# Group norm and banded attention on eight cores: the last 48 statistics tiles turned by TensorE

## The chip, the cores and the metric

The program runs on all 8 cores of one Trainium2 chip. Each core has a tensor engine (TensorE, PE in the rows), a vector engine (VectorE, DVE), a scalar engine (ScalarE, ACT), GpSimd (POOL) and a sync engine (SyncE, SP), which here issues all transfers. Operands lie in SBUF, 128 partitions wide; TensorE writes to PSUM, whose eight banks hold 512 float32 values in each partition. The time of a run is the device time of the slowest core in microseconds (us). All arithmetic is float32, or the float32r form of it in the large products.

## The reference

The input x has the shape (2, 128, 256, 256): 2 images, 128 rows, 256 positions in a row, 256 channels.

```python
g = v.reshape(B_, H_, W_, 32, 8)                 # _gn: 32 groups of 8 channels
m = jnp.mean(g, axis=(1, 2, 4), keepdims=True)   # over a whole image and the group's channels
s = jnp.var(g, axis=(1, 2, 4), keepdims=True)
xn = ((g - m) / jnp.sqrt(s + 1e-5)).reshape(v.shape)
qkv = xn.reshape(256, 256, 256) @ w_in.T + b_in  # then 4 heads of 64
scores = q @ k.T / 8, kept where |i - j| <= 16   # along a row of 256 positions
y = (softmax(scores) @ v) @ w_out.T + b_out
return x + y
```

The mean and the variance of a group are taken over all rows of an image. So no row can be normalised before all of its image has been read.

## The kernel before, in words

**Who has what.** Four cores share an image. Each computes the output of its own 32 rows (`x_own`), and reads the other 96 rows (`x_rest`) for the statistics alone: 64 and 192 tiles of 128 tokens, 33.5 MB for each core.

**First stage, statistics.** The tokens come in units: two units of 32 tiles of the core's own rows, five of 32 tiles of the others' rows, and a tail of two units of 16. The last of these is cut into two pieces by channels (128 channels each), so there are ten pieces. A unit of 32 tiles is 4 MB. They land in `stat_ring`, a ring of three slots of 32 tiles each; `load_stat` (line 303) issues the transfers in order on SyncE, and waits ahead of each for the work on the unit that had its place. The weights' transfers stand behind them on SyncE.

Of a unit every group of 8 channels is one `bn_stats` of VectorE (`take_stats`, line 840): it reads, in each partition, 8 neighbouring channels of all the unit's tiles there (256 values in a unit of 32 tiles, 128 in one of 16) and leaves counts, means and summed squares in `lane_stat`. ScalarE takes some groups of the units that are not the core's own (`HELP`: 8 of 32, or 6 of 16): two activations for each group, Identity and Square, with a summing output (`sum_stats`, line 630). GpSimd subtracts the first unit's mean from VectorE's means and squares the difference (`deviations`, lines 807 and 811). TensorE adds all of these over the partitions by products with constant matrices into a PSUM bank `ps_sums` (`meet_stats`, from line 384): three products for a unit. The last piece's difference and square are VectorE's own (`finish`, lines 854 and 858). Ahead of the last products TensorE makes fillers, products of 512 columns whose result nobody reads (`keep_warm`, 8 and 2 by `WARM_BEFORE`, 4 more behind).

While the first two units come, TensorE turns them (`turn_own`, line 371: 4 transposes of 128x128 into one PSUM bank), and ScalarE copies the banks to `x_raw`, which holds the core's own rows by channel.

**Hand-over.** `finish` then runs on VectorE: it multiplies `ps_sums` by a mask that keeps each channel's own group (line 862, `sum_parts`), reduces that (line 866, `sums`), derives mean, variance and the root of it (the root itself on ScalarE), and writes `w_hi`, the first third of the input weights times the inverse deviation (line 879). ScalarE subtracts the mean from the first pair and writes the other two thirds of `w_hi` (line 649). `project_first` is the first product on TensorE that needs them.

**Second stage, pairs of rows.** For each of 16 pairs TensorE projects q, k and v (three products for each term: the factors are split into a high and a low part), makes the scores and the weighted sums and projects the output. VectorE, ScalarE and GpSimd mask, take exponents, divide and add. The order in every engine's queue is written out by hand, with semaphores between the engines. The change touches nothing in this stage.

## Time and profile before

| | us |
|---|---|
| median of 3 runs | 379.91 |
| lowest and highest run | 378.68 and 380.76 |
| profiled execution, its own time | 379.34 |
| its span on the slowest core (core 5), which the rows below are of | 377.7 |
| spans of all eight cores | 373.5 to 377.7 |
| busy on core 5: TensorE, VectorE, ScalarE, GpSimd | 294.1, 275.1, 205.8, 139.0 |

The span is the time from a core's first to its last instruction. The profiled execution's own time is 1.6 us above the span of its slowest core. Start times in the rows are counted from the span's start. A row of a timeline gives start, duration, engine, line, operation, and what is written and read; "x24" says that it merges 24 instructions, and the bracket behind it says how long the engine sat idle ahead of it and what ended that. The rows of the chain of waits follow the work that ended last back to what released it.

### The profile page before, as it was taken

To read this page: it belongs to the slowest core of one execution; us is meant where nothing else is said; L and a number is where in the kernel's file an instruction comes from. 1 tells how busy PE (TensorE), PEld (TensorE's weight loads), DVE (VectorE), ACT (ScalarE), POOL (GpSimd) and SP (SyncE) were. 2 spreads that over 40 slices of the span, in tenths; PEclk is the share of its full clock that TensorE was granted. 3 is DMA by queue.
4 is the path that set the end of the run, shared out by engine and by line. 5 is a ranking of instruction groups with operands and counts; after the bars stand their busy time and mean duration, and the time that the engine had idled before them with its cause. 6 is when DMAs were issued, how large, how long until landed. Compare 5 with 4: busy or idle time off the path is not lost.

```text
span 377.7 us, 10797 instructions; the slowest of 8 cores (373.5 to 377.7 us)
## 1 busy us (share of the span) xinstructions
PE 294.1 (78%) x4259; PEld 249.6 (66%) x4259; DVE 275.1 (73%) x524; ACT 205.8 (54%) x443; POOL 139.0 (37%) x104
## 2 busy tenths in 40 slices
PE   0086711111178999999999999999999999999984
PEld 0074511111166778988988889888898888988874
DVE  0197658745988898878687686876968768697782
ACT  0099999745978447346173461734626436254340
POOL 1000010000023997926639266293562835520011
PEclk9999965555559999999999999999999999999989
DMA  7999999999971210404214033030330303303014
GB/s 213 324 336 363 339 344 344 348 333 323 281 202 41 74 58 2 113 2 113 82 35 113 2 114 98 19 114 11 103 108 9 114 22 93 109 8 114 3 57 113
DMA packets 25426, 52.80 MB, mean 140 GB/s; under 512 B 928, under 2 KB 22176, under 8 KB 24608
## 3 DMA queue, kind: packets, MB, share of 16 engines
q1 hardware_dynamic: 25376, 52.12, 44.0%
q8 instruction: 34, 0.56, 0.6%
q14 instruction: 16, 0.13, 0.2%
HBM read 43.72 MB, written 8.39 MB: 138 GB/s over the span
## 4 chain that ended last, share of the span: by engine, by line
PE 64%; DMA 12%; issue 11%; ACT 7%; DVE 5%; DVEq 0%; SPq 0%; ACTq 0%
PE ring L354 42%; PE ps_y L354 12%; PE ps_o L354 8%; DMA stat_ring<-in_x_rest 7%; DMA unit_mine<-in_unit 4%; ACT ring L630 4%; PE ring L371 2%; ACT x_raw L614 2%; DVE prob L1005 1%; DVE x_raw L990 1%; DVE total L1001 1%; ACT prob L678 0%; DVE peak L936 0%; DVE wo_lo L1037 0%; DVE score L931 0%
## 5 line engine op out<-in xcount | busy, mean ns | idle before, releaser
L354 PE MATMUL ring<-xT,w_hi 128*128 128x512 f32 x384 | 123.1, 403 | 1.7 <-DVE w_hi L879 0.8
L840 DVE BATCH_NORM_STATS2 lane_stat<-stat_ring 128x6 f32<-128x256 f32 (+1 forms) x236 | 70.8, 390 | 40.3 <-DMA stat_ring<-in_x_rest 20.3
L354 PEld LDWEIGHTS ring<-xT,w_hi 128*128 128x128 f32 x384 | 69.5, 188 | 23.4 <-issue 8.2
L354 PE MATMUL ring<-xT,w_lo 128*128 128x512 f32 x192 | 74.6, 394 | 0.0
L797 POOL TENSOR_TENSOR xT<-x_centred,xT 128x1024 fp32r<-128x1024 f32 x15 | 36.4, 2427 | 79.9 <-ACT xT L640 79.3
L695 ACT ACTIVATE oT<-ps_o 128x1024 fp32r<-128x1024 f32 x15 | 15.4, 1027 | 81.3 <-PE ps_o L354 80.0
L793 POOL TENSOR_SCALAR x_centred<-x_raw,neg_mean 128x512 f32<-128x512 f32 x30 | 54.1, 1815 | 6.6 <-DVE xT L902 6.6
L630 ACT ACTIVATE ring<-stat_ring,minus_first 128x256 f32<-128x256 f32 (+1 forms) x104 | 45.1, 434 | 12.0 <-DMA stat_ring<-in_x_rest 11.8
L784 POOL TENSOR_TENSOR x_raw<-x_raw,b_out 128x1024 f32<-128x1024 f32 x16 | 37.9, 2368 | 35.8 <-DVE probT L1012 32.4
L354 PE MATMUL ps_y<-wo_hi,oT 128*128 128x256 f32 x256 | 49.7, 287 | 1.0 <-DVE x_raw L990 1.0
L666 ACT ACTIVATE q_apart<-ring,bq 64x512 f32<-64x512 f32 x62 | 42.1, 681 | 1.7 <-PE ring L354 1.0
L354 PEld LDWEIGHTS ps_y<-wo_hi,oT 128*128 128x128 f32 x256 | 41.6, 194 | 2.0 <-issue 1.3
L354 PEld LDWEIGHTS ring<-xT,w_lo 128*128 128x128 f32 x192 | 36.0, 188 | 9.1 <-issue 0.3
L371 PE MATMUL ring<-unit_mine,stat_ring 128*128 128x128 f32 x128 | 20.9, 302 | 25.4 <-DMA unit_mine<-in_unit 18.3
L354 PE MATMUL ps_o<-lane_sum,share_one 128*128 128x16 f32 (+2 forms) x16 | 4.3, 346 | 46.4 <-ACT ring L630 46.4
L807 POOL TENSOR_TENSOR lane_moved<-lane_stat,first_mean 128x48 f32<-128x48 f32 (+3 forms) x9 | 2.6, 285 | 101.6 <-DVE lane_stat L840 54.0
L354 PE MATMUL ps_y<-wo_lo,oT 128*128 128x256 f32 x128 | 36.5, 285 | 0.0
L371 PEld LDWEIGHTS ring<-unit_mine,stat_ring 128*128 128x128 f32 x128 | 15.6, 155 | 30.5 <-issue 30.4
L640 ACT ACTIVATE xT<-x_raw,neg_mean 128x512 fp32r<-128x512 f32 x32 | 21.4, 716 | 25.8 <-PE ring L354 25.8
L354 PEld LDWEIGHTS ps_o<-lane_sum,share_one 128*128 128x128 f32 x16 | 3.9, 300 | 47.7 <-issue 47.7
L354 PE MATMUL ring<-k_sb,q_apart 128*64 128x64 f32 x1024 | 33.4, 224 | 0.0
L354 PEld LDWEIGHTS ring<-k_sb,q_apart 128*64 128x64 f32 x1024 | 31.2, 138 | 2.9 <-issue 1.1
(82 smaller groups left out, 445.6 us busy)
## 6 DMA issues: line engine op xcount, KB each, us to landing
stat_ring<-in_x_rest SPq DMA_DIRECT2D x5, 4096.0 KB, 24.8
stat_ring<-in_x_own SPq DMA_DIRECT2D x2, 4096.0 KB, 22.1
x_raw<-in_x_own SPq DMA_DIRECT2D x16, 512.0 KB, 5.8
out<-x_raw SPq DMA_DIRECT2D x15, 512.0 KB, 4.7
stat_ring<-in_x_rest SPq DMA_DIRECT2D x1, 2048.0 KB, 22.8
stat_ring<-in_x_rest SPq DMA_DIRECT2D x2, 1024.0 KB, 14.5
w_in<-in_w_in_t SPq DMA_DIRECT2D x1, 512.0 KB, 7.6
mask<-in_mask SPq DMA_DIRECT2D x1, 512.0 KB, 8.4
```

Source lines behind the costliest of these rows:

```text
L354: return pe.matmul(o, l, r, start=start, stop=stop)
L371: last = pe.transpose(ring[:, done % (2 * KH), P * j:P * (j + 1)], slot(piece)[:, TT * pair + j, P * k:P * (k + 1)], unit)
L614: act.activation(x_raw[:, n // KH, n % KH].rearrange("c (p j) -> c j p", j=TT), ring[:, n % (2 * KH)].rearrange("c (j p) -> c j p", j=TT), ...
L630: act.activation(ring[:, done % (2 * KH), 0:UNITS[u] * GS].rearrange("p (j c) -> p j c", c=GS), slot(piece)[:, :, first:first + GS], funct ...
L640: last = act.activation(xT[:, t % 2, 0, k, HALO:HALO + RING], x_raw[:, t, k], ACT.Identity, bias=neg_mean[:, k:k + 1])
L666: last = act.activation(q_apart[lanes, m, :, e], ring[lanes, QV.start + m].rearrange("p (a b) -> p a b", b=QB), ACT.Identity, bias=bq[lane ...
L695: act.activation(oT[:, 0], ps_o[:], ACT.Identity).then_inc(ohi_made, 1)
L784: pool.tensor_tensor(residual_of(t), residual_of(t), b_out[:].unsqueeze(1).broadcast_to([P, TT, C]), ALU.add).then_inc(res_made, 1)
L793: last = pool.tensor_scalar(x_centred[:, k], x_raw[:, t, k], neg_mean[:, k:k + 1], None, ALU.add)
L797: pool.tensor_tensor(xT[:, h, 1, :, tokens], x_centred[:], xT[:, h, 0, :, tokens].bitcast(F32), ALU.subtract).then_inc(xlo_made, 1)
L840: last = dve.bn_stats(lane_stat[:, u, g].rearrange("p e s -> p (e s)"), slot(piece)[:, :, first:first + GS])
L990: dve.tensor_tensor(y, ps_y[:, s], y, ALU.add).then_inc(y_kept, 1)
```

## The change

The tail becomes three units of 16 tiles, with two whole units fewer ahead of it, and the last 48 tiles are no units any more: they come in 12 groups of 4 tiles (`QUADS`), 512 KB each, with a transfer and a semaphore of their own. TensorE turns each group, as it turns the core's own rows: for each half of the channels four transposes into one of the four banks of `ring`, so that a partition holds 512 values of one channel. On such a half VectorE makes one `bn_stats` of 512 values from PSUM (`take_half`); of five halves (`BY_ACT`) ScalarE takes two summing activations instead (`sum_turned_half`). The sums of these groups are met per channel by two products for groups 0 to 9, two in `meet_rest` (one of which brings in the old sums, masked and reduced beforehand by `reduce_lanes`), and two for groups 10 and 11, in another bank, `ps_turned`. `finish` reduces that bank without the mask. GpSimd forms difference and square of groups 0 to 9, VectorE those of the last two. ScalarE's scratch output, which was in `ring`, goes to `w_lo` in SBUF. The fillers change: 15 of 64 columns ahead of the second of the others' units, 12 of 512 columns ahead of the groups, 3 behind the sums.

Core of the diff:

```diff
 TOGETHER = 2
 SLOTS = 3
 WHOLE = 32
-TAIL = (16, 16)
-
-HELP = {(32, 2): 8, (16, 2): 6, (16, 1): 3}
-
-WARM_END, WARM_BEFORE = 4, (8, 2, 0)
+TAIL = (16, 16, 16)
+
+QUADS = 12
+BY_ACT = (1, 3, 5, 7, 9)
+LATE_QUADS = 2
+
+HELP = {32: 8, 16: 6}
+
+WARM_END, EVEN_UP, WARM_BEFORE = 3, 15, 12
...
+    rest_units = (REST * SEQ // P - sum(TAIL) - TT * QUADS) // WHOLE
     UNITS = [WHOLE] * (own_units + rest_units) + list(TAIL)
...
+        def place(u):
+
+            return sum(UNITS[:u]) // WHOLE, sum(UNITS[:u]) % WHOLE
+
+        def slot(u):
+            n, start = place(u)
+            return stat_ring[:, n % SLOTS, C * start:C * (start + UNITS[u])].rearrange("p (j c) -> p j c", c=C)
...
+        def quad_place(q):
+            return (sum(UNITS) + TT * q) // WHOLE, (sum(UNITS) + TT * q) % WHOLE
+
+        def quad(q):
+            n, start = quad_place(q)
+            return stat_ring[:, n % SLOTS, C * start:C * (start + TT)]
...
+            cut = GROUPS - (HELP[UNITS[piece]] if piece >= own_units else 0)
+            return slice(0, cut), slice(cut, GROUPS)
...
+        def is_act(q, k):
+
+            return k == KH - 1 and q in BY_ACT
+
+        HALVES = [(q, k) for q in range(QUADS) for k in range(KH)]
...
+        def half_bank(half):
+            return ring[:, half % (2 * KH)]
+
+        one_group = same_group[:].rearrange("p g c -> p (g c)")
+        share_group = same_group_share[:].rearrange("p g c -> p (g c)")
+
+        def trash(n):
+
+            return w_lo[:].rearrange("p k c -> p (k c)")[:, RING * (n % 3):RING * (n % 3 + 1)]
...
+            def wait_for_slot(before):
                 if before >= 0:
 
                     sp.wait_ge(stat_taken, before + 1)
-                    if before < OWN_PIECES:
+                    if before < own_units:
                         sp.wait_ge(x_turned, KH * PAIRS_OF_UNIT * (before + 1))
                     else:
                         sp.wait_ge(lane_summed, 2 * summed_before(before + 1))
-                sp.dma_start(landing(piece), source(piece)).then_inc(piece_in(piece)[0], 16)
+
+            def load_stat(u):
+                wait_for_slot(place(u)[0] - SLOTS)
+                sp.dma_start(landing(u), source(u)).then_inc(piece_in(u)[0], 16)
 
             load_stat(0)
             sp.dma_start(unit_mine[:], unit_mine_d).then_inc(first_in, 16)
-            for piece in range(1, len(PIECES)):
-                load_stat(piece)
+            for u in range(1, len(UNITS)):
+                load_stat(u)
+            for q in range(QUADS):
+                if quad_place(q)[1] == 0:
+                    wait_for_slot(quad_place(q)[0] - SLOTS)
+                sp.dma_start(quad(q), quad_source(q)).then_inc(quad_in[q], 16)
...
+            def keep_warm(n, place=ps_warm, width=RING):
 
                 for _ in range(n):
-                    mm(place, wo_hi[:, 0, 0:P], wo_hi[:].rearrange("p k c -> p (k c)"))
+                    mm(place[:, 0:width], wo_hi[:, 0, 0:P], wo_hi[:].rearrange("p k c -> p (k c)")[:, 0:width])
...
-                if piece >= len(PIECES) - len(WARM_BEFORE):
-
-                    pe.wait_ge(warm_made, 1)
-                    keep_warm(WARM_BEFORE[piece - len(PIECES)])
...
+                pe.wait_ge(squares_made, piece + 1)
+                last = mm(ps_sums[:, :, gs], shares[UNITS[u]][:], lane_moved[:, :, u, gs], start=False, stop=end)
+                if end:
+                    last.then_inc(lanes_met, 1)
+
+            def turn_quad(q):
+
+                pe.wait_ge(quad_in[q], 16)
+                for k in range(KH):
+                    half = KH * q + k
+                    before = half - 2 * KH
+                    if before >= 0 and is_act(*HALVES[before]):
+
+                        pe.wait_ge(turned_summed, 2 * (BY_ACT.index(before // KH) + 1))
+                    elif before >= 0:
+
+                        pe.wait_ge(turned_taken, taken_before(before) + 1)
+                    for j in range(TT):
+                        first = C * j + P * k
+                        last = pe.transpose(half_bank(half)[:, P * j:P * (j + 1)], quad(q)[:, first:first + P], unit)
+                    last.then_inc(half_turned, 1)
+
+            def meet_turned(quads):
+
+                pe.wait_ge(turned_taken, taken_before(KH * quads.stop))
+                mm(ps_turned[:, 1, :, quads], one_group, lane_turned[:, :, quads, :, 2], start=False, stop=False)
+
+                end = quads.stop == QUADS
                 if end:
                     pe.wait_ge(last_dev, 2)
                 else:
-                    pe.wait_ge(squares_made, piece + 1)
-                last = mm(ps_sums[:, :, gs], shares[UNITS[u]][:], lane_moved[:, :, u, gs], start=False, stop=end)
+                    pe.wait_ge(turned_squared, 1)
+                last = mm(ps_turned[:, :, :, quads], share_group, moved_turned[:, :, :, quads], start=False, stop=end)
                 if end:
                     last.then_inc(stats_met, 1)
+
+            def meet_rest():
+
+                pe.wait_ge(turned_summed, 2 * len(BY_ACT))
+                mm(ps_turned[:, :, KH - 1, 0:len(BY_ACT), 0], one_group, sum_turned[:], start=False, stop=False)
+
+                pe.wait_ge(lanes_reduced, 1)
+                mm(ps_turned[:, :, :, 0, 0], unit, sums_lanes[:], start=False, stop=False)
...
             mm(ps_sums, share_one[:], zeros[:].rearrange("p (s g e) -> p s g e", s=2, e=2), stop=False)
-            for piece in range(len(PIECES)):
-                meet_stats(piece)
+            pe.wait_ge(first_kept, 2)
+            mm(ps_turned, share_one[:], zeros[:, 0:2 * KH * QUADS * 2].rearrange(
+                "p (s k q e) -> p s k q e", s=2, k=KH, e=2), stop=False)
+            pe.wait_ge(x_kept, PAIRS * KH)
+            for u in range(len(UNITS) - 2):
+                if u == own_units + 1:
+                    pe.wait_ge(warm_made, 1)
+                    keep_warm(EVEN_UP, width=D)
+                meet_stats(u)
+            keep_warm(WARM_BEFORE)
+            pe.wait_ge(groups_set, 2)
+            for q in range(QUADS):
+                turn_quad(q)
+                if q == 1:
+                    meet_stats(len(UNITS) - 2)
+                if q == QUADS // 2 - 1:
+                    meet_stats(len(UNITS) - 1)
+            meet_turned(slice(0, QUADS - LATE_QUADS))
+            meet_rest()
+            meet_turned(slice(QUADS - LATE_QUADS, QUADS))
             carry_bias()
             keep_warm(WARM_END)
             project_first()
...
-                        if done >= 2 * KH:
-                            act.wait_ge(lane_summed, done - 2 * KH + 1)
-                        act.activation(ring[:, done % (2 * KH), 0:UNITS[u] * GS].rearrange("p (j c) -> p j c", c=GS),
+                        if done >= 3:
+                            act.wait_ge(lane_summed, done - 2)
+                        act.activation(trash(done)[:, 0:UNITS[u] * GS].rearrange("p (j c) -> p j c", c=GS),
...
+            def sum_turned_half(q):
+
+                half = KH * q + KH - 1
+                act.wait_ge(half_turned, half + 1)
+                for n, function in enumerate((ACT.Identity, ACT.Square)):
+
+                    done = 2 * BY_ACT.index(q) + n
+                    if done == 0:
+                        act.wait_ge(lane_summed, 2 * summed_before(len(UNITS)))
+                    if done >= 3:
+                        act.wait_ge(turned_summed, done - 2)
+                    act.activation(trash(done), half_bank(half), function, bias=minus_base[:, KH - 1:KH],
+                                   accum_out=sum_turned[:, n, BY_ACT.index(q):BY_ACT.index(q) + 1]
+                                   ).then_inc(turned_summed, 1)
...
-            for piece in range(OWN_PIECES, len(PIECES)):
+            for piece in range(own_units, len(UNITS)):
...
+            act.wait_ge(base_kept, 2)
+            for q in BY_ACT:
+                sum_turned_half(q)
+            act.wait_ge(fin_dve, 3)
             act.activation(rough[:], variance[:], ACT.Sqrt).then_inc(roots_made, 1)
...
+            pool.memset(lane_turned[:], 0.0).then_inc(consts_set, 1)
+            pool.memset(moved_turned[:], 0.0).then_inc(consts_set, 1)
...
+            early = slice(0, QUADS - LATE_QUADS)
+            odd = slice(0, QUADS - LATE_QUADS, 2)
+            pool.wait_ge(base_kept, 1)
+            pool.wait_ge(consts_set, CONSTS)
+            pool.wait_ge(turned_taken, taken_before(KH * early.stop))
+            pool.tensor_tensor(moved_turned[:, 0, 0, early], lane_turned[:, 0, early, :, 1],
+                               base[:, 0:1].unsqueeze(2).broadcast_to([P, early.stop, 2]), ALU.subtract
+                               ).then_inc(turned_moved, 1)
+            pool.tensor_tensor(moved_turned[:, 0, 1, odd], lane_turned[:, 1, odd, :, 1],
+                               base[:, 1:2].unsqueeze(2).broadcast_to([P, early.stop // 2, 2]), ALU.subtract
+                               ).then_inc(turned_moved, 1)
+            pool.wait_ge(turned_moved, KH)
+            pool.tensor_tensor(moved_turned[:, 1, :, early], moved_turned[:, 0, :, early],
+                               moved_turned[:, 0, :, early], ALU.mult).then_inc(turned_squared, 1)
+
+            pool.wait_ge(turned_taken, taken_before(len(HALVES)))
             pool.memset(q_apart[:], 0.0).then_inc(apart_cleared, 1)
...
+            def take_half(half):
+
+                q, k = HALVES[half]
+                dve.wait_ge(half_turned, half + 1)
+                dve.bn_stats(lane_turned[:, k, q].rearrange("p e s -> p (e s)"), half_bank(half)
+                             ).then_inc(turned_taken, 1)
+
+            def reduce_lanes():
+
+                dve.wait_ge(lanes_met, 1)
+                dve.tensor_tensor(
+                    sum_parts[:].rearrange("p n k g e -> p (n k) g e"),
+                    ps_sums.rearrange("p s (k g) e -> p (s k) g e", k=KH),
+                    mine.unsqueeze(1).unsqueeze(3).broadcast_to([P, 2 * KH, HG, 2]), ALU.mult).then_inc(lanes_parted, 1)
+                dve.wait_ge(lanes_parted, 1)
+                dve.tensor_reduce(sums_lanes[:], sum_parts[:].rearrange("p n k g e -> p n k (g e)"), AX_X, ALU.add
+                                  ).then_inc(lanes_reduced, 1)
...
-                u, _ = PIECES[-1]
...
+                late = slice(QUADS - LATE_QUADS, QUADS)
+                dve.wait_ge(turned_taken, taken_before(len(HALVES)))
+                dve.tensor_tensor(moved_turned[:, 0, :, late], lane_turned[:, :, late, :, 1],
+                                  base[:].unsqueeze(2).unsqueeze(3).broadcast_to([P, KH, LATE_QUADS, 2]), ALU.subtract
                                   ).then_inc(last_dev, 1)
```

The rest of the diff declares buffers and semaphores, renames pieces to units, and renumbers the steps of `finish`.

## Rows read from the trace of the kernel before

**Rows 1.** the page's 40 slices: busy tenths of the 16 DMA engines
```profile
DMA  7999999999971210404214033030330303303014
```

**Rows 2.** chain that ended last, in order of time: start us, us, what
```profile
65.89 27.48 DMA stat_ring<-in_x_rest
...
115.29 0.36 DVE w_hi L879
```

**Rows 3.** VectorE's timeline, 60 to 116 us: start us, us, line, operation
```profile
68.39 7.93 DVE L840 BATCH_NORM_STATS2 lane_stat<-stat_ring 128x6 f32<-128x256 f32 x24 [3.54 <-DMA stat_ring<-in_x_rest]
...
93.46 17.97 DVE L840 BATCH_NORM_STATS2 lane_stat<-stat_ring 128x6 f32<-128x256 f32 x76 [4.02 <-DMA stat_ring<-in_x_rest]
...
111.83 0.19 DVE L858 TENSOR_TENSOR lane_moved<-lane_moved 128x26 f32<-128x26 f32 x1
...
113.66 0.29 DVE L866 TENSOR_REDUCE sums<-sum_parts 128x4 f32<-128x128 f32 x1
```

**Rows 4.** transfers into stat_ring: SyncE's issues (start us) and landings (us after issue)
```profile
46.43 11.41 SPq L312 DMA_DIRECT2D stat_ring<-in_x_rest  x2
...
stat_ring<-in_x_rest SPq DMA_DIRECT2D x1, 4096.0 KB, 21.9
...
L312 SPq DMA_DIRECT2D stat_ring<-in_x_rest x8: 328/331/11267, 2.6 to 90.4; - x8
...
stat_ring<-in_x_rest SPq DMA_DIRECT2D x1, 1024.0 KB, 15.8
```

**Rows 5.** stretches: us, PE busy (x), clock, DMA share, GB/s
```profile
8.00:28.00 20.00, 8.37 (x48) 1.00 1.01 328
...
28.00:93.00 65.00, 21.30 (x118) 0.67 1.00 341
...
97.00:104.00 7.00, 1.57 (x6) 0.50 1.02 277
```

**Rows 6.** groups of instructions, 0 to 150 us, shapes apart: busy us, mean ns
```profile
L931 DVE TENSOR_TENSOR score<-ring,mask 128x512 f32<-128x512 f32 x2 | 1.4, 688 | 0.5 <-PE ring L354 0.5
...
L630 ACT ACTIVATE ring<-stat_ring,minus_first 128x256 f32<-128x256 f32 x80 | 36.7, 458 | 12.0 <-DMA stat_ring<-in_x_rest 11.8 <-ACT minus_first L711 0.2
```

**Rows 7.** TensorE's timeline at 24.5 us
```profile
24.49 0.63 PE L371 MATMUL ring<-unit_mine,stat_ring 128*128 128x128 f32 x4 [0.29 <-ACT x_raw L614]
```

**Rows 8.** groups of TensorE's matmuls, 18 to 22 us and 30 to 46 us
```profile
L371 PE MATMUL ring<-unit_mine,stat_ring 128*128 128x128 f32 x18 | 4.1, 422 | 18.3 <-DMA unit_mine<-in_unit 18.3
...
L371 PE MATMUL ring<-unit_mine,stat_ring 128*128 128x128 f32 x71 | 11.2, 280 | 5.3 <-ACT x_raw L614 5.3
```

**Rows 9.** stretches of TensorE, columns as in rows 5
```profile
30.00:46.00 16.00, 10.95 (x71) 1.00 1.01 342
...
50.00:51.00 1.00, 0.64 (x3) 0.51 1.18 393
```

**Rows 10.** TensorE's timeline, 106 to 113 us
```profile
106.64 3.76 PE L354 MATMUL ps_y<-wo_hi 128*128 128x512 f32 x8
...
112.75 0.40 PE L354 MATMUL ps_o<-lane_moved,share 128*128 128x52 f32 x2
```

**Rows 11.** second part of w_in: issue, landing, and ScalarE's first use
```profile
103.64 0.43 SPq L323 DMA_DIRECT2D w_in<-in_w_in_t  x1
...
w_in<-in_w_in_t SPq DMA_DIRECT2D x1, 512.0 KB, 7.6
...
115.98 1.69 ACT L649 ACTIVATE w_hi<-w_in,rough 128x256 fp32r<-128x256 f32 x4
```

**Rows 12.** core 4: span, last issue and landing into stat_ring, w_hi
```profile
core 4: 377.3 us, clock 0.918
...
L312 SPq DMA_DIRECT2D stat_ring<-in_x_rest x8: 327/330/11705, 2.6 to 90.7; - x8
...
stat_ring<-in_x_rest SPq DMA_DIRECT2D x1, 1024.0 KB, 16.8
...
115.57 0.62 DVE L879 TENSOR_SCALAR w_hi<-w_in,rough 128x256 fp32r<-128x256 f32 x2 [0.17 <-DVE rough L876]
```

More of the change, by code:

```diff
@@ L574, in _ @@
             pe.wait_ge(consts_set, CONSTS)
-            for piece in range(OWN_PIECES):
+            for piece in range(own_units):
                 turn_own(piece)
@@ L838, in take_stats @@
                 for g in range(taken.start, taken.stop):
[L839 removed]
+                    first = GS * g
                     last = dve.bn_stats(lane_stat[:, u, g].rearrange("p e s -> p (e s)"),
```

142 lines of the change are left out of this document (69 added, 73 removed).

## The prediction, as it was put on record

> **What bounds the kernel now.** I read first the profile's 40 slices: for the first hundred microseconds the row of the DMA engines stands at nines, and after that it never does again [rows 1]. The first stage, which reads every token for the statistics, is bound by transfers; the rest is the pair pipeline. The chain of waits names the hand-over: up to 93 us its long piece is a transfer into `stat_ring` [rows 2]. What follows I read in VectorE's timeline [rows 3]. After the unit at 68.39 it is done in 7.93 us and idle until the next one lands. But from 93.46 it runs 17.97 us without a gap, to 111.43: the last whole unit and the 16-tile tail, 76 small `bn_stats`. So at the end the stage is bound no longer by transfers but by VectorE being late on what has landed.
>
> How late follows from the transfers [rows 4]. The last statistics transfer was issued at 90.4 and landed 15.8 us later, at 106.2. The weights' first product waits for `w_hi`, which VectorE starts at 115.29 [rows 2]. Between landing and `w_hi` lie 9.1 us, and that distance is what the change can shorten. Nothing behind it is edited, so a `w_hi` that starts earlier moves the end by as much, as long as TensorE and the weights are there.
>
> **Part 1: the transfers.** The last 96 tiles of the stage were one unit of 32, one of 32, and 16+16; they become three units of 16 and twelve groups of 4 (512 KB each, 4 KB runs). The bytes are the same. The unit before them landed at 46.43 + 21.9 = 68.3 [rows 4]. The waits for ring slots on SyncE fall on units 2, 3 and 4, all done by about 76.5 (68.39 + 7.93 on VectorE), with 16 us of transfers still queued, so I cost them at nothing; behind them on SyncE stand the later groups and then the weights. Rates [rows 5]: 341 GB/s with long runs, 328 while the core's own tokens came in 4 KB runs, 277 for the old column halves (512-byte runs). 48 tiles are 6.29 MB: 18.4 us at 341 and 19.2 us at 328. The last group lands at 68.3 + 18.4 + 19.2 = 105.9, call it 106.0 against 106.2 before. Bounds for the twelve groups: 18.4 us (as long runs) and 22.7 us (as the 277 of the halves); I take 328, the row with the same run length.
>
> **Part 2: VectorE keeps pace.** A `bn_stats` over 256 values takes 7.93/24 = 0.330 us, one over 128 takes (17.97 - 7.93)/52 = 0.193 us [rows 3]. The straight line through both gives 0.60 us for 512. No `bn_stats` from PSUM is in the trace; the nearest row, a 512-wide operation that reads PSUM, lasts 0.69 us [rows 6]. Bounds 0.60 and 0.69; I take 0.60 from start to start and 0.69 for the last one. The three 16-tile units land at 74.5, 80.6 and 86.8 and cost 26 x 0.193 = 5.0 us each, so VectorE leaves the last one at 91.8. By then three groups have landed. Nineteen halves at 0.60 and the reduction of the lanes (two operations of 0.29, the second in [rows 3]) need 12.0 us; 14.2 us remain until 106.0, and with a new group each 1.6 us (0.524 MB at 328) and three halves for each two groups the backlog is gone near 97. ScalarE takes the other five halves: one activation over 256 values is 0.46 us [rows 6], so two over 512 cost under 2 us for each 3.2 us between its halves. Its scratch moves from PSUM to SBUF; even 0.1 us more per activation would stay inside its waits. GpSimd's three operations for the first ten groups run while groups 10 and 11 land.
>
> **Part 3: TensorE.** A half is four transposes, 0.63 us at the full clock [rows 7]; a group is at most 1.26 us of the 1.6. The twelve fillers, by the 8 in 3.76 us before [rows 10] some 5.6 us, run from about 82.5 to 88.2, in the wait for group 0 (88.4): they start when the first 16-tile unit has been summed, the fifteen narrow ones run earlier, while it waits for a unit's sums. I cost both at nothing. If the cover were gone, 1 us of filler would delay group 0 by 1 us, and VectorE has no use for it before 91.8.
>
> **Part 4: from the last landing to `w_hi`.** Landing to start 0.1 (68.3 to 68.39); four transposes 0.63; the semaphore 0.10; two `bn_stats` 0.60 + 0.69; difference and square as before, 111.43 to 111.83 + 0.19, 0.59 us; the closing product 0.40 [rows 10] with 0.16 for its two semaphores, 0.56; the reduction, its start to `w_hi`, 115.29 - 113.66 = 1.63 [rows 2, 3]. Sum 4.9 us. The mask multiplication of `sum_parts` leaves this stretch (0.40 us with its wait), and so does the 0.73 us that the closing product came late behind fillers (square ready 112.02, product 112.75). The new products for groups 0 to 9 and for the lanes stand between the last transposes (107.2) and the closing one: four, about 0.25 us apart, done by 108.3, while VectorE's square is ready at 108.8.
>
> `w_hi` then starts at 106.0 + 4.9 = 110.9 instead of 115.29: 4.4 us on this core, whose span would be 373.3. But the kernel's time is that of the slowest core. Core 4 ended at 377.3; its last transfer landed at 90.7 + 16.8 = 107.5 and its `w_hi` started at 115.57 [rows 12], 8.1 us later, so it has only 3.2 + 0.2 = 3.4 us to gain and ends at 373.9. That is the new slowest: 377.7 - 373.9 = 3.8 us. The profiled execution's own time is 379.34, so 375.5; the median of the runs is 0.57 above it, so 376.1, which I forecast.
>
> **A rule that speaks against it.** Between 30 and 46 us TensorE did nothing but transposes, and the granted clock was 1.00 all the time; it fell to half only in the stretch from 50 us, after that work had ended [rows 9]. The Trainium skill, TensorE: Matmul & The Clock Gate, section Part 4: PE-mode transpose, states that transposes do not count as busy for the clock gate the way matmuls do. By that rule the clock would fall during the groups, and the time would be that of the first rival below, 382.2 instead of 376.1; this trace disagrees with the rule.
>
> **Rivals.**
>
> *The clock is at its lower level when the last group lands (slower).* In the first microseconds the transposes ran at 0.20 us each (18 from 18.33 to 22, mean 422 ns against about 280 later) [rows 8]. At that pace a group takes 1.63 us, no less than it takes to land, and TensorE, which the full banks hold until 92.5, would need 10 x 1.63 and 1.6 us for a unit's three products (0.40 each at the full clock [rows 10], somewhat more here): 110.4 instead of 107.0, 3.4 late. The closing product costs 0.3 more, and the first projection runs slowly until the clock is back: ten of its 24 products of 512 columns at the fillers' 0.47 us [rows 10] instead of half of it lose 2.4. Together 6.1: 382.2, slower than before. It decides if the clock is at half when group 2 is turned and doesn't come back in the 14 us after it. For it: gaps in TensorE's work around 89 to 92.5. Against it: [rows 9], and the fillers just before. Chance 0.07.
>
> *The twelve small transfers come at 277 GB/s or overlap badly.* 22.7 instead of 19.2 us: 3.5 late, 379.6, no difference. For it: 512 KB transfers are the smallest of the stage. Against it: with all of them queued ahead, the slow row had 512-byte runs, these have 4 KB. Chance 0.13; in a third of that it is half as bad and still faster.
>
> *The weights become the wait.* The second part of `w_in` landed at 103.64 + 7.6 = 111.2; ScalarE first needed it at 115.98 [rows 11], 0.7 us after `w_hi`, so now at 111.6. Cover 0.4 us. If it lands 1.4 us later, the keys' projection waits 1 us: 377.1. Chance 0.08.
>
> *More than forecast:* the groups at the rate of long runs (0.8 us), and core 4 no worse than core 5: 374.5. Chance 0.06.
>
> **How the numbers follow.** The forecast holds 0.66. Its own range is 374.6 to 377.7 (the two `bn_stats` prices 0.2, the closing products 0.3, the rate between 341 and 310, which cores end last). Some 0.5%, 1.9 us, is what a measurement here tells from no change. Faster: 0.66 + 0.08 + 0.06, less the edge of the forecast, and the mild third of the slow transfers, 0.82; same 0.11; slower 0.07. From 374.3 to 378.8 the range leaves out the clock, the worst of the slow transfers and the edge below, under 2 in 10.
>
> **What would show it.** After the change: the last transfer into `stat_ring` landing near 106; VectorE idle between halves from about 97 on, waiting for TensorE; a `bn_stats` with PSUM input of 0.60 to 0.69; the granted clock at 1.00 from about 88 on; `w_hi` near 111; the pair pipeline as long as before. The prediction is wrong if VectorE still runs without gaps to the end, if transposes last 0.4 us each, if the last group lands after 108, or if the projection waits for `w_in`.

## The result, and the profile after

The changed kernel took 374.9 us (median of 4 runs, 374.61 to 375.28) beside 379.92 for the kernel before: a ratio of 0.987, 95% interval 0.984 to 0.990. That is 5.0 us faster where 3.8 us and 376.1 were forecast. On another chip, in the experiments below, it took 376.27 beside 380.47, a ratio of 0.990 (0.987 to 0.994), 4.2 us. The forecast, 0.990 of before, lies inside both intervals. In some executions, whatever the kernel, the cores of a die run at a lower granted clock and end some per cent later: ratios and their intervals leave these out, and the finer units below ran only so, which leaves their time without a comparison.

The profiled execution took 375.11 us; its spans are 371.7 to 373.5 (before 373.5 to 377.7). VectorE's timeline on core 5, with core 4 the slowest again, answers to [rows 3]:

```profile
69.26 17.97 DVE L976 BATCH_NORM_STATS2 lane_stat<-stat_ring 128x6 f32<-128x256 f32 x76 [3.53 <-DMA stat_ring<-in_x_rest]
88.13 5.12 DVE L976 BATCH_NORM_STATS2 lane_stat<-stat_ring 128x6 f32<-128x128 f32 x26 [0.90 <-DMA stat_ring<-in_x_rest]
93.16 4.92 DVE L984 BATCH_NORM_STATS2 lane_turned<-ring 128x6 f32<-128x512 f32 x8
98.33 0.70 DVE L984 BATCH_NORM_STATS2 lane_turned<-ring 128x6 f32<-128x512 f32 x1 [0.24 <-PE ring L464]
...
106.27 1.30 DVE L984 BATCH_NORM_STATS2 lane_turned<-ring 128x6 f32<-128x512 f32 x2 [0.68 <-PE ring L464]
108.06 1.30 DVE L984 BATCH_NORM_STATS2 lane_turned<-ring 128x6 f32<-128x512 f32 x2 [0.49 <-PE ring L464]
109.45 0.17 DVE L1007 TENSOR_TENSOR moved_turned<-lane_turned,base 128x8 f32<-128x8 f32 x1
109.73 0.17 DVE L1011 TENSOR_TENSOR moved_turned<-moved_turned 128x8 f32<-128x8 f32 x1
110.51 0.26 DVE L1014 TENSOR_REDUCE sums<-ps_o 128x4 f32<-128x96 f32 x1 [0.62 <-PE ps_o L403]
...
112.12 0.61 DVE L1027 TENSOR_SCALAR w_hi<-w_in,rough 128x256 fp32r<-128x256 f32 x2 [0.18 <-DVE rough L1024]
```

Read the brackets. From 88.13 to 98.1 VectorE has work waiting for it; from 98.33 on it is idle ahead of nearly every group and released by TensorE (`PE ring`). The 18 us without a gap that ended the stage before are gone. The 512-wide `bn_stats` take 0.61 us from start to start (4.92 for eight) and 0.70 alone. `w_hi` starts at 112.12 instead of 115.29.

TensorE on the same core, answering to [rows 10], shows what released VectorE:

```profile
83.63 4.86 PE L403 MATMUL ps_y<-wo_hi 128*128 128x512 f32 x12
89.57 1.06 PE L464 MATMUL ring<-unit_mine,stat_ring 128*128 128x128 f32 x8 [1.08 <-DMA stat_ring<-in_x_rest]
...
105.53 1.07 PE L464 MATMUL ring<-unit_mine,stat_ring 128*128 128x128 f32 x8 [0.31 <-DMA stat_ring<-in_x_rest]
107.32 1.06 PE L464 MATMUL ring<-unit_mine,stat_ring 128*128 128x128 f32 x8 [0.72 <-DMA stat_ring<-in_x_rest]
...
110.04 0.37 PE L403 MATMUL ps_o<-moved_turned,same_group_share 128*128 128x16 f32 x2 [0.18 <-DVE moved_turned L1011]
110.25 1.11 PE L403 MATMUL ps_y<-w_out,b_in 128*128 128x256 f32 x4
111.01 1.04 PE L403 MATMUL ps_y<-wo_hi 128*128 128x512 f32 x3
112.62 2.51 PE L403 MATMUL ring<-xT,w_hi 128*128 128x512 f32 x8 [0.57 <-DVE w_hi L1027]
```

The last groups wait for their transfers: the stage is bound by transfers to its end. The last group starts at 107.32, so by the 0.1 us from landing to start it landed near 107.2, and `w_hi` comes 4.9 us behind the landing; before it was 9.1, the longest of the eight cores. By the transfers' own records, on the mean of the eight, the last landing stands where it was (106.7 us, 106.8 before), the way from there to `w_hi` takes 5.1 us instead of 8.1, and the rest from the projection to the end 260.5 instead of 260.4. So the 2.9 us by which the mean span of these two executions falls lie between the last landing and the first weights.

The rates on core 5 (us, busy times, clock, DMA share, GB/s), answering to [rows 5], show no loss in the small transfers until 104. In the last 3.2 us the rate falls to 271; there 519 of the 687 packets are under 2 KB, which the groups' runs of 4 KB are not: the weights' transfers, issued from 89.5 on, come alongside.

```profile
28.00:68.00 40.00, 22.32 (x127) 17.60 (x127) 27.64 (x86) 38.40 (x91) 2.29 (x8) 0.78 1.00 339
...
86.00:97.00 11.00, 8.28 (x54) 6.64 (x52) 10.10 (x40) 7.32 (x34) 1.13 (x4) 0.92 1.00 335
97.00:104.00 7.00, 5.03 (x40) 4.15 (x38) 5.13 (x10) 3.69 (x12) 0.00 (x0) 1.00 1.01 340
104.00:107.20 3.20, 2.13 (x16) 1.72 (x16) 1.96 (x4) 1.45 (x4) 0.65 (x3) 1.00 0.95 271
```

One thing is not as forecast. On three cores (4, 6 and 7) the clock fell again between 88 us and the projection. This is core 4: two stretches of TensorE (us, busy, clock, DMA share, GB/s), and then its timeline.

```profile
92.00:109.90 17.90, 12.78 (x101) 1.00 0.92 305
109.90:113.40 3.50, 3.50 (x10) 0.51 0.03 11
```

```profile
109.90 0.55 PE L403 MATMUL ps_o<-moved_turned,same_group_share 128*128 128x16 f32 x2 [0.18 <-DVE moved_turned L1011]
110.29 2.05 PE L403 MATMUL ps_y<-w_out,b_in 128*128 128x256 f32 x4
111.78 1.78 PE L403 MATMUL ps_y<-wo_hi 128*128 128x512 f32 x3
113.40 2.01 PE L403 MATMUL ring<-xT,w_hi 128*128 128x512 f32 x8
```

The granted clock is 0.51, the lower level, from 109.9 to 113.4. The bias products and the fillers take almost twice core 5's time, and the projection, with no bracket, has waited for nothing but TensorE itself: it starts 1.23 us behind `w_hi` (112.17) instead of 0.50.

### The profile page after: what moved, and what is told of

It reads as the page before. It is cut to its first block, busy times and chain, and to the rows that moved or that the text cites. A ratio compares the mean times of both kernels' runs of the same rounds, so it can differ in the third digit from the quotient of the medians.

```text
span 373.5 us, 11063 instructions; the slowest of 8 cores (371.7 to 373.5 us)
## 1 busy us (share of the span) xinstructions
PE 308.9 (83%) x4373; PEld 262.0 (70%) x4373; DVE 276.3 (74%) x523; ACT 201.8 (54%) x423; POOL 141.1 (38%) x109
## 4 chain that ended last, share of the span: by engine, by line
PE 62%; DMA 14%; issue 9%; DVE 6%; ACT 4%; SPq 3%; POOLq 1%; DVEq 0%; ACTq 0%
PE ring L403 42%; PE ps_y L403 10%; DMA stat_ring<-in_x_rest 10%; PE ps_o L403 8%; DMA unit_mine<-in_unit 5%; SPq L366 3%; ACT x_raw L712 2%; PE ring L420 1%; ACT w_lo L728 1%; DVE prob L1153 1%; DVE total L1149 1%; DVE x_raw L1138 1%; POOLq L105 1%; DVE probT L1160 1%; ACT prob L791 0%
## 5 line engine op out<-in xcount | busy, mean ns | idle before, releaser
L976 DVE BATCH_NORM_STATS2 lane_stat<-stat_ring 128x6 f32<-128x256 f32 (+1 forms) x214 | 60.0, 363 | 32.6 <-DMA stat_ring<-in_x_own 21.3
L403 PEld LDWEIGHTS ps_y<-wo_hi,oT 128*128 128x128 f32 x256 | 40.7, 189 | 2.0 <-issue 1.2
L728 ACT ACTIVATE w_lo<-stat_ring,minus_first 128x256 fp32r<-128x256 f32 (+1 forms) x84 | 37.5, 449 | 4.6 <-DMA stat_ring<-in_x_rest 4.4
L403 PE MATMUL ps_o<-probT,v_sb 32*64 32x64 f32 x1920 | 31.4, 219 | 0.7 <-DVE probT L1160 0.7
L403 PEld LDWEIGHTS ps_o<-probT,v_sb 32*64 32x64 f32 x1920 | 29.4, 133 | 1.7 <-issue 0.8
L1071 DVE TENSOR_TENSOR score<-ring,mask 128x1024 f32<-128x1024 f32 x14 | 17.1, 1222 | 17.8 <-PE ring L403 17.8
## 6 DMA issues: line engine op xcount, KB each, us to landing
w_in<-in_w_in_t SPq DMA_DIRECT2D x1, 512.0 KB, 14.4
```

The costliest lines, as they stand in the source:

```text
L403: return pe.matmul(o, l, r, start=start, stop=stop)
L728: act.activation(trash(done)[:, 0:UNITS[u] * GS].rearrange("p (j c) -> p j c", c=GS), slot(piece)[:, :, first:first + GS], function, bias= ...
L976: last = dve.bn_stats(lane_stat[:, u, g].rearrange("p e s -> p (e s)"), slot(piece)[:, :, first:first + GS])
L1071: dve.tensor_tensor(score[:], ring[:, KS].rearrange("p s (a b) -> p (s a) b", b=KB), mask[:].rearrange("p (a b) -> p a b", b=KB), ALU.add) ...
```

## The experiments

The experiments ran on three chips, each with its own runs of the kernel before (medians 380.24, 380.47 and 380.42), and ratios are to these: on the first the finer units, "all halves on VectorE", "short runs" and "no fillers"; on the second the change again, "holding the clock", "a smaller last group" and "before, with fewer late fillers"; on the third the other four. Two theories stand against each other at first: the gain is the shorter way from the last landing to `w_hi`, which the wide statistics of turned halves give; or it is something beside that (finer units, the old tail's fillers, long runs).

**The change again.** No edit.

> The changed kernel itself, unaltered, on this chip and beside more runs of the kernel before, so that the others of this call have it to be held against. My theory (the gain is the shorter way from the last landing to the first weights, on every core): the mean span of the eight cores falls by 4 to 5 us, and the time to 0.985 to 0.990 of before. Rival (a part of the gain was the chance that before's profiled execution had two late cores): the mean span falls by the 2.9 us that the two profiles show, and the ratio is 0.991 or more.

Measured: 376.27 (6 runs), 0.9904 (0.9873 to 0.9936). The mean span of the eight cores is 373.7 beside 377.1 (16 runs of before), 3.4 us less, and the slowest core on average 374.9 beside 378.8, 3.9 less. So neither 4 to 5 nor 2.9: the mean falls by 3.4, and the cores end closer together (slowest less mean: 1.2 instead of 1.8), which gives another half microsecond.

**Smaller units, not turned.**

```diff
-TAIL = (16, 16, 16)
...
+TAIL = (16, 16, 16, 8, 8)
+
+QUADS = 0
+BY_ACT = ()
+LATE_QUADS = 0
+
+HELP = {32: 8, 16: 6, 8: 6}
+
+WARM_END, EVEN_UP, WARM_BEFORE = 4, 0, (8, 2, 0)
...
```

The closing sums, the mask in `finish` and the fillers are again those of the kernel before.

> The changed kernel with the same 96 last token tiles read as units of 16, 16, 16, 8 and 8 tiles, none turned by TensorE: VectorE takes 26 statistics of each unit straight from the landing buffer, ScalarE six groups, and the closing sums go by the old way. My theory (the 512-wide statistics of turned halves are what shortens the way from the last landing to the first weights): a statistic of 64 columns costs about 0.124 us, worked out from 0.330 us at 256 and 0.193 us at 128 columns in the trace of before, so the last unit takes 26 x 0.124 = 3.2 us after its landing near 107.2 us, the old closing way takes 3.3 us more, and the first weights stand near 113.7 us against 112.1: 1.5 us over the changed kernel, about 376.4 us, or 0.991 of the kernel before. Rival 1 (finer units alone are the gain, turning adds nothing): 375 us, 0.987. Rival 2 (VectorE has no time to spare, the finer units make it fall behind): over 378 us, 0.995 or more.

These five units are 64 tiles and not 96 as the expectation has it: a whole unit stands ahead of them. Measured: 399.98, which is not compared. `w_hi` comes at 116.1 to 119.0 us over the eight cores, later than before's 115.29 on core 5 (113.1 to 116.2 on all) and far from the 113.7 of my theory. Its core 1, VectorE and then TensorE:

```profile
81.37 17.97 DVE L916 BATCH_NORM_STATS2 lane_stat<-stat_ring 128x6 f32<-128x256 f32 x76 [5.33 <-DMA stat_ring<-in_x_rest]
100.00 11.68 DVE L916 BATCH_NORM_STATS2 lane_stat<-stat_ring 128x6 f32<-128x128 f32 x78 [0.67 <-DMA stat_ring<-in_x_rest]
...
114.54 0.29 DVE L956 TENSOR_TENSOR sum_parts<-ps_o,unit_mine 128x128 f32<-128x128 f32 x1 [2.21 <-PE ps_o L396]
```

```profile
112.85 0.57 PE L396 MATMUL ps_o<-lane_sum,share_one 128*128 128x12 f32 x2 [2.38 <-ACT w_lo L689]
```

A statistic of 64 columns takes (11.68 - 26 x 0.193)/52 = 0.128 us, as estimated, but 26 of them are 3.3 us for a unit that lands in 3.1, and so VectorE again runs without a gap from the last 16-tile unit to the end. ScalarE is later still: the closing sums wait 2.38 us for it. My estimate had only the last unit in it; the second rival was right. Finer units alone are no gain.

**All halves on VectorE.**

```diff
-BY_ACT = (1, 3, 5, 7, 9)
+BY_ACT = ()
```

> The changed kernel with all 24 turned halves on VectorE and none on ScalarE. My theory (the last landings set the end and VectorE has room): VectorE stood idle for 3.5 us between halves from 98 us on, five more statistics of 0.61 us are 3.05 us, of which those of the early groups come while it is still behind: the time rises by 0 to 0.7 us, 375 to 375.7 us. Rival (VectorE's keeping pace is what the five halves on ScalarE buy): all 3.05 us stand at the end, 378 us, 0.995 of the kernel before.

Measured: 376.79 (5 runs), 0.9901 (0.987 to 0.9933), about 0.5 us over the changed kernel's 376.27 on another chip, which the runs can't tell from nothing. `w_hi` comes 4.8 us behind the last group's start on every core, as in the change. VectorE had the room; the help of ScalarE is worth little.

**Short runs.**

```diff
-                sp.dma_start(quad(q), quad_source(q)).then_inc(quad_in[q], 16)
+                for k in range(KH):
+                    part = quad(q)[:, P * TT * k:P * TT * (k + 1)].rearrange("p (j c) -> p j c", c=P)
+                    sp.dma_start(part, quad_source(q)[:, :, P * k:P * (k + 1)]).then_inc(quad_in[q], 16)
...
-                pe.wait_ge(quad_in[q], 16)
+                pe.wait_ge(quad_in[q], 16 * KH)
...
```

> The changed kernel with each of the twelve groups loaded by two transfers, one for each half of the channels, so in runs of 512 bytes instead of 4 KB; nothing else differs. My theory (the landing of the last group sets the end, and runs of 512 bytes move at 277 instead of 340 GB/s, as in before's last unit): 6.3 MB take 22.7 instead of 18.5 us, the last group lands 3.5 to 4 us later, and the time rises by as much, to 378.5 to 379 us, 0.996 to 0.999 of the kernel before. Rival (VectorE or TensorE sets the end, or the slow part of before was slow for another reason than its runs): less than 1 us, under 376 us.

Measured: 385.1, 1.011 (1.006 to 1.015), more than I expected. Core 5, same stretches as above:

```profile
86.00:97.00 11.00, 7.71 (x39) 6.15 (x37) 9.46 (x41) 7.67 (x36) 1.14 (x4) 0.79 0.91 242
97.00:104.00 7.00, 4.03 (x32) 3.50 (x33) 3.19 (x5) 2.90 (x8) 0.00 (x0) 1.00 1.01 250
104.00:112.00 8.00, 4.23 (x34) 3.40 (x33) 4.37 (x8) 2.34 (x7) 0.39 (x2) 1.00 0.99 241
```

The rate is 241 to 250 GB/s, below before's 277 (there long runs shared the stretch). `w_hi` starts between 116.4 and 121.1 on the eight cores, against 111.1 to 113.6 in the run of the change. On the mean core `w_hi` is 6.5 us later and the span 6.6 us longer than there: a later landing goes to the end in full, so the transfers do set it. Some of it is clock: on core 0, the slowest, the last groups' transposes ran at half, and `w_hi` came 6.0 us behind the last group's start instead of 4.8.

**No fillers ahead of the groups.**

```diff
-WARM_END, EVEN_UP, WARM_BEFORE = 3, 15, 12
+WARM_END, EVEN_UP, WARM_BEFORE = 3, 0, 0
```

> The changed kernel without the 15 fillers of 256 columns and the 12 of 512 columns ahead of the groups; the three ahead of the projection stay. My theory (the turning itself raises the clock, as the granted clock of 1.00 from 30 to 46 us, with nothing but transposes of own tiles, lets me think): the first one or two groups run at 1.2 GHz, the rest at 2.4, and the time is within 0.5 us of the changed kernel, 375 to 375.5 us. Rival (the rule that transposes don't count as busy for the clock): all twelve groups run at 1.2 GHz, eight transposes take about 2.1 us instead of 1.06, twelve groups 25 us instead of 18, so the last group ends near 114 us and the time is 380 to 382 us, 1.00 or more of the kernel before.

The narrow fillers are 64 columns wide, not 256. Measured: 377.87 (10 runs), 0.993 (0.9906 to 0.9955): neither. On core 5 (us, busy, clock, DMA share, GB/s):

```profile
84.00:89.00 5.00, 0.00 (x0) 0.50 0.91 306
89.90:94.00 4.10, 3.48 (x16) 0.50 0.97 307
96.00:110.00 14.00, 11.47 (x93) 0.99 0.99 322
```

TensorE did nothing from 84 to 89, then two groups of transposes at half, and from about 96 the clock is at the upper level; on all eight cores it rose between 92 and 97, with transposes and the three small products of one unit's sums as the only work. The time is 1.6 us above the change's 376.27, but that is from another chip; by the ratios it is 1.0, and their intervals overlap. The profiles say more. On the mean core `w_hi` came 0.8 us later (113.27 against 112.43), and the loop over the pairs took 1.1 us longer (261.4 against 260.3). In it TensorE stood for 0.6 to 1.4 us on every core with nothing that released it ("issue").

**Holding the clock.**

```diff
                 turn_quad(q)
+                if 2 <= q < QUADS - 1:
+                    keep_warm(1)
...
             meet_rest()
+            keep_warm(1, width=D)
```

> The changed kernel with one filler of 512 columns behind each of the groups 3 to 11 and one of 256 columns ahead of the closing products. My theory (on cores 4 and 7 the clock fell to 1.2 GHz near 110 us because TensorE stood idle between the groups, and that cost them 0.6 to 0.7 us between w_hi and the projection): the clock stays at 2.4 GHz on all cores from 90 us to the projection, no core starts the projection later than 0.6 us behind w_hi, and the time falls by 0.2 to 0.7 us, 374.2 to 374.8 us. Rival (fillers in the way: each takes 0.3 us ahead of a group that may already have landed): the last group is turned up to 0.3 us later and the time rises by as much.

The filler ahead of the closing products is 64 columns wide, not 256 as the expectation has it. Measured: 389.9, 1.025 (1.021 to 1.029), far outside both. `w_hi` came nearly as in the change (mean 112.8). From the projection to the end it took 270.7 us on the mean core instead of 260.3. TensorE's waits behind 117 us on core 5 (total us, times, longest), and three of its rows:

```profile
PE ring L403 <- issue: 10.7, 13, 1.5
```

```profile
190.45 0.40 PE L403 MATMUL ring<-xT,w_lo 128*128 128x512 f32 x1 [0.48 <-issue]
206.34 0.50 PE L403 MATMUL ring<-xT,w_lo 128*128 128x512 f32 x1 [0.21 <-issue]
222.34 0.40 PE L403 MATMUL ring<-xT,w_hi 128*128 128x512 f32 x1 [0.44 <-issue]
```

The stalls come about once a pair, 16 us apart, in the midst of products whose operands are long there. The loop's instructions are the same as in the change; what differs is that TensorE's queue holds 4383 matmuls instead of 4373, ten more ahead of the loop.

**Ten more fillers, elsewhere.**

```diff
-WARM_END, EVEN_UP, WARM_BEFORE = 3, 15, 12
+WARM_END, EVEN_UP, WARM_BEFORE = 3, 25, 12
```

> The changed kernel with 25 instead of 15 narrow fillers, all in the same wait of TensorE near 56 to 63 us, where nothing is queued behind them that anyone waits for. My theory (the 11 stalls of about 0.9 us in the loop of the run that held the clock, with no releaser, come from ten more instructions ahead of the loop on TensorE's queue, wherever they stand): the same stalls, 9 to 10 us, about 385 to 387 us, 1.015 to 1.025 of the kernel before, with the first weights no later than 113 us on average. Rival (the stalls came from the fillers' place between the groups): nothing in the loop, 375 to 376.5 us.

Measured: 387.99, 1.020 (1.017 to 1.023). The same stalls, 8.8 to 11.3 us on each core; `w_hi` at 112.5 on the mean. Core 2:

```profile
PE ring L403 <- issue: 9.9, 10, 1.8
```

**The clock held, the count kept.** The edit of "holding the clock" and:

```diff
-WARM_END, EVEN_UP, WARM_BEFORE = 3, 15, 12
+WARM_END, EVEN_UP, WARM_BEFORE = 3, 5, 12
```

> The run that held the clock (one 512-wide filler behind each of groups 3 to 11, a 256-wide one ahead of the closing products), with 5 instead of 15 narrow fillers, so that TensorE's queue holds exactly as many matmuls ahead of the loop as in the changed kernel. My theory (the loop's stalls go by the number of instructions ahead of it): no stall, the clock at 2.4 GHz on nearly all cores from 90 us on, and 0.2 to 0.7 us less than the changed kernel, about 375.5 us on this chip, 0.986 to 0.9895 of the kernel before. Rival (the fillers' place makes the stalls): 385 us or more, as with them before.

Measured: 376.32 (6 runs), 0.9897 (0.9876 to 0.9917). No stall on any core, so the count decides, not the place. But nothing is gained either: the clock fell between 90 and 100 on cores 3, 4 and 5, and between 110 and 117 on 3 and 4, all the same. The fillers between the groups did not hold it.

**Narrow fillers only.**

```diff
-WARM_END, EVEN_UP, WARM_BEFORE = 3, 15, 12
+WARM_END, EVEN_UP, WARM_BEFORE = 3, 27, 0
```

> The changed kernel with 27 narrow fillers and no wide ones ahead of the groups, so as many matmuls ahead of the loop as in the changed kernel, but nothing that raises the clock ahead of the groups. It divides the 2.2 us that leaving out all fillers cost into clock and loop. My theory (without fillers the first two groups ran at 1.2 GHz and the first weights came 0.8 us later, and one or two stalls in the loop made the other 0.9 us): no stalls, the clock rises at 92 to 97 us, and the time is 0.5 to 1 us above the changed kernel, 376.8 to 377.3 us here, 0.990 to 0.992 of before. Rival 1 (the clock costs nothing, as VectorE is behind anyhow at that time): as the changed kernel, 376.3 us, 0.989. Rival 2 (it was all the clock): 2 us above, 378.3 us, 0.994.

Measured: 376.21 (6 runs), 0.9899 (0.9877 to 0.9922): as the change. The clock rose between 92 and 96 and `w_hi` stood at 112.9 on the mean, 0.5 us behind, yet the time does not show it. So the twelve wide fillers buy nothing that can be measured, and what "no fillers" lost in the loop, 1.1 of the 1.9 us on the mean core of its profile, goes by the count.

**A smaller last group.** The last four tiles as two groups of two.

```diff
-QUADS = 12
+QUADS = 13
+    TILES = [TT] * (QUADS - LATE_QUADS) + [TT // 2] * LATE_QUADS
...
-                    for j in range(TT):
+                    for j in range(TILES[q]):
...
+            pool.tensor_scalar(late_group_share[:], spread, RING / 4 / COUNT, None, ALU.mult).then_inc(groups_set, 1)
```

> The changed kernel with the last group of four tiles loaded, turned and taken as two groups of two tiles, so 13 groups. My theory (behind the last landing stand one group's turning, 1.06 us, and a statistic of 0.61 us for its second half, and both go with the number of tiles): turning 0.53 us and a statistic of 256 values 0.33 us, so about 0.5 + 0.3 + 0.3 = 1 us less from the last landing to the first weights, 4.8 to 3.9 us, and the time falls by 0.5 to 1 us, to 374 to 374.5 us. Rival (two more small transfers and two more products cost as much as they save, or the landing moves back): within 0.4 us of the changed kernel.

Measured: 375.42 (6 runs, 374.94 to 375.69), 0.9874 (0.9848 to 0.9901), beside 376.27 (375.65 to 378.39) for the change on the same chip: 0.85 us less, as expected. The ratios' intervals overlap, but of the single runs only the fastest of the change lies below the slowest of this one. `w_hi` starts at 111.6 on the mean of the cores instead of 112.4. VectorE on core 0:

```profile
107.38 2.62 DVE L988 BATCH_NORM_STATS2 lane_turned<-ring 128x6 f32<-128x512 f32 x6 [0.94 <-PE ring L467]
110.10 0.17 DVE L1011 TENSOR_TENSOR moved_turned<-lane_turned,base 128x8 f32<-128x8 f32 x1
...
112.77 0.62 DVE L1031 TENSOR_SCALAR w_hi<-w_in,rough 128x256 fp32r<-128x256 f32 x2 [0.18 <-DVE rough L1028]
```

On all eight cores VectorE takes the last six halves (two of 512 values, four of 256) without a gap, so at the very end it is the bound again and not the last landing. The size came out as expected; that its parts are the ones I named can't be read from the rows.

**Both.** Small last groups and the fillers behind the groups, `EVEN_UP` 4.

> The last group as two of two tiles, and the fillers behind the groups, with 4 narrow fillers so that the number of matmuls ahead of the loop is again that of the changed kernel. My theory: both gains add, 0.85 us from the two small groups as measured and 0.2 to 0.5 us from the clock, 374.9 to 375.3 us here, 0.985 to 0.9865 of the kernel before, the fastest of all. Rival (a filler stands ahead of the two small groups, which land 0.8 us apart and leave no room for it): no faster than the two small groups alone, 375.4 us, 0.9874.

Measured: 375.39 (5 runs), 0.9877 (0.9856 to 0.9898): as the small groups alone, which fits the clock fillers having bought nothing by themselves. The two versions with a small last group are the fastest.

**Before, with fewer late fillers.**

```diff
-WARM_END, WARM_BEFORE = 4, (8, 2, 0)
+WARM_END, WARM_BEFORE = 4, (8, 0, 0)
```

> The kernel before with the two 512-wide fillers ahead of the first half of the last unit left out; the eight ahead of the last whole unit stay. It asks how much of before's 9.1 us from the last landing to the first weights was TensorE being late behind its own fillers (cores 0, 1, 5 and 6 had 3.7 to 4.2 us from the last statistic to the first weights, the others 3.27). My theory: 0.77 us less on the late cores, nothing on the others, 0.2 to 0.7 us in all, 0.998 to 0.9995 of before, so at most a seventh of the change's gain. Rival: most of the change's gain was this lateness, and the time falls by 2 us or more; or, the other way, the clock stays at 1.2 GHz without them and the time rises.

Measured: 380.15 (13 runs), 0.9992 (0.9975 to 1.0009). No difference that can be told. In the profile this hides two opposite effects. On five cores the way from the last statistic to `w_hi` is 3.3 to 3.5 us (before 3.3 to 4.2 on all eight). On cores 3, 6 and 7, whose clock stays at 0.50 until past 116 us, it is 4.4 to 4.5: there the second half of the rival came true. So the time alone doesn't price the lateness; before's profile does. There, what the late cores have above 3.26 us is 0.35 us on the mean of the eight cores, beside the 3.1 us by which the change brings `w_hi` forward. The lateness of the closing product behind fillers is a small part of the gain.

## Why the prediction was right, and where it was not

**Part 1, the transfers:** right in kind, 1.2 us short in size. The last group landed near 107.2 on core 5 and not at 106.0: the unit ahead of the 96 tiles was in at 69.2 instead of 68.3, and the three 16-tile units took 18.8 us instead of 18.4, until 88.0. The twelve groups took the 19.2 us of the forecast, but by another road: 335 to 340 GB/s for most of it, better than the 328 I took for their run length, and 271 at the end beside the weights. That the mean comes out at 328 is luck. That the landing decides is shown by the short runs.

**Part 2, VectorE keeps pace:** right. 0.61 us from start to start (0.60 forecast), 0.70 for the last (0.69); waiting for TensorE from 98.1 (near 97). With all halves on VectorE it still kept up.

**Part 3, TensorE:** a group took 1.06 us, below the bound of 1.26; the twelve fillers ran from 83.6 to 88.5 in the wait for group 0. "I cost both at nothing" is the step that needs mending. It holds in the place where the fillers stand, but their number shifts all that follows in TensorE's queue: ten more cost 11.7 us, 27 fewer some 1 to 1.6, which the ratios alone don't tell from nothing, and counts that keep the total cost nothing wherever and however wide the fillers were. The prediction had neither a rival nor a term for this. The change brings 114 more matmuls (4373 instead of 4259) and lies, as before did, at a count with hardly a stall (at most 0.4 us, on two cores of one execution); the name `EVEN_UP` suggests that the 15 were chosen for it, but no run tells.

**Part 4, landing to `w_hi`:** right, 4.9 us from 107.2 to 112.12 as summed, and on core 4, which I took for the slowest, `w_hi` at 112.17 against 112.2. There the agreement is partly luck: its last group landed at 106.9, where the sum has 107.3, and the way from there took 5.3 us. What the forecast did not have is what comes behind: core 4's projection started 0.73 us late for the clock, and from there to the end it took 260.1 us instead of 261.2; the waits shown there with a releaser are 2.8 us instead of 3.4, the rest I did not trace. The two nearly cancel, which is luck too. The weights did not become the wait: the second part of `w_in`, issued at 96.2, landed 14.4 us later, 2.2 us before ScalarE used it at 112.81 without a gap.

**The clock.** My check "1.00 from about 88 on" missed on three of eight cores, two of them at the hand-over, for 0.6 to 0.7 us each there. So the first rival came true in small, at the end of the stage, not while the groups are turned. Its price for a turned group at the lower level, 1.63 us, came from rows at 18 to 22 us, where the granted clock was 1.00 [rows 5]; at 0.50, in "no fillers", a group took 1.94 us. By the rule weighed against the change, "no fillers" would have taken 380 to 382 us, as its expectation estimates, with all groups at the lower level; measured were 377.87 and a clock that rose on all eight cores. The rule, that transposes do not count as busy for the clock gate the way matmuls do, is from the Trainium skill, TensorE: Matmul & The Clock Gate, Part 4: PE-mode transpose. The trace disagrees with it here, though the three small products stood among the transposes; with transposes alone the clock stayed at 1.00 before [rows 9]. Why it fell again on some cores and not on others is open; fillers between the groups did not prevent it.

**The size.** 5.0 or 4.2 us against 3.8. The forecast was built on one execution of before, and on one slowest core taken over to the next. On core 5 `w_hi` came 3.2 us earlier where 4.4 were forecast, and the span met its 373.3 (373.5 measured) because the pairs took 260.9 us instead of 261.9: luck, as on core 4, for on the mean core they took as long as before. Over many runs on the second chip the mean core gains 3.4 us and the spread of the cores shrinks by half a microsecond. The spread was in no term of the sum. A part of it shows in the two profiles: from the last landing to `w_hi` the cores took 7.3 to 9.1 us before and 5.0 to 5.3 after. The rest was not settled.

## What to carry to other kernels

When a stage that is bound by transfers ends in a backlog, count what stands between the last landing and the first use, and shape the last pieces so that the slowest engine's cost of each stays below its landing time: here wide statistics did that and small units did not. That the engine idles where fillers stand does not make them free; compare kernels at equal instruction counts on the engine, or a shift in its queue will be read as the effect of the edit.

## What the runs showed of the hardware that I had not expected

**Stalls of TensorE that look like waits for its own instructions.** In "holding the clock" the records of the instruction queue on core 5 show loads of 16,384 bytes starting at 172.0, 188.0, 204.1, 220.0 and so on, and the stalls end at 174.42, 190.45, 206.34 and 222.34: each 2.2 to 2.5 us behind the start of a load. So the stalls look like waits for code; that is argued from this distance, on one core, and the load itself is over in some 0.9 us. The stretch from 204.0 to 206.5 us around one of them, by the queues (packets, MB, share):

```profile
core 5 of [0, 1, 2, 3, 4, 5, 6, 7], span 385.9 us
...
q1 hardware_dynamic: 451, 0.45, 54.8%
q8 instruction: 1, 0.02, 2.3%
```

q8 brings one packet of instructions into it (2.3% of 16 engines for 2.5 us). The Trainium skill, Runtime: NRT & Kernel Launch, section Instruction fetch mechanics, states that instructions are refilled in blocks of 16 KiB, 256 instructions, and that crossing a block is mostly hidden. The size agrees with the records; hidden it is in the changed kernel, which makes such loads too, and not, if the stalls are waits for code, in the two with ten more. What position in the loop costs what was not tried beyond the counts above, nor was the change without its 15 narrow fillers alone.

**Runs of 512 bytes cost more than a quarter of the rate:** 241 to 250 GB/s against 335 to 340 with 4 KB up to 104 us, both queued well ahead, and 4 KB runs in 512 KB transfers were as fast as the 4 MB ones (339). The transfers with short runs were also half as large (256 KB), which no run separates.
